# Second attention layer: two heads by one quarter of the own tokens in each score block

## What was changed

A block holds two heads by one quarter of the own tokens (64 rows each), so a quarter needs just 128, 256, 384 or 512 keys: 10 blocks for two heads. Units are lists of pieces (chunk, pair, quarter, column); there are 41: 10 for each of the first three chunks and 11 for the last. The bias table has one part for each quarter, with the odd head's slope folded in. Queries and keys of later chunks are projected two units sooner, the split queries lie in other buffers, the second chunk's keys are stacked ahead of its queries, and the bias table, larger now, is loaded later. The diff, cut to its core:

```diff
-        q1_h, q1_l = aT_h[:, 2:4, OWN:SEQ], aT_l[:, 2:4, OWN:SEQ]
+        q1_h, q1_l = pT_all[:, 3072:3584], tables[:, 768:1280].bitcast(f32r)
...
-        UNITS = 3 * H1 // 2
-        CU = UNITS // CH
-        GU = UNITS * GR // H1
-        QUERIES_AT = (3, 2, 2)
+        COUPLE = [[(0, 3, 0)], [(0, 2, 0), (0, 0, 3 * P)], [(0, 1, 0), (1, 1, 2 * P)],
+                  [(1, 3, 0)], [(1, 2, 0), (1, 0, 3 * P)]]
+        PIECES = [[(c, 2 * a + r, t, at) for r, t, at in unit]
+                  for c in range(CH - 1) for a in range(PAIRS // 2) for unit in COUPLE]
+        CU, GU = len(PIECES) // (CH - 1), len(COUPLE)
+        LAST_UNIT = len(PIECES)
+        PIECES += [[(CH - 1, r, 1, 0), (CH - 1, r + 1, 1, 2 * P)] for r in (0, 2)]
+        PIECES += [[(CH - 1, r, 0, r * P) for r in range(PAIRS)]]
+        LATE_UNIT = len(PIECES)
+        PIECES += [[(CH - 1, r, t, 0)] for r in range(PAIRS) for t in (3, 2)]
+        UNITS = len(PIECES)
+        QUERIES_AT = (1, 1, 1)
+        KEYS_AT = {6: (0,), 7: (1,), 8: (2,), 9: (3,)}
...
-                ahead = 1 if c < 2 else PAIRS
+                ahead = 1 if c == 0 else PAIRS
...
-            sp.dma_start(rel_t[:, :], rel).then_inc(s_rel, 16)
             load_bias(0, 0)
             for name, _, _ in LOADS[4:LOAD_NO["value1"] + 1]:
                 load(name)
+                if name == "q4":
+                    sp.dma_start(rel_t[:, :], rel).then_inc(s_rel, 16)
...
-                for H, which, cols in heads_of(u):
-                    last = nc.tensor.matmul(SC[u % 3][:, cols],
-                                            q_stack[c % 2][0:3 * PR, r, H % 2, which * P:(which + 1) * P],
-                                            k_stack[c % 2][0:3 * PR, r, 0:YK if which else XK], start=True, stop=True)
+                for c, r, t, at in PIECES[u]:
+                    if (c, r) not in stacked:
+                        stacked.add((c, r))
+                        pe.wait_ge(s1_stack[c % 2][r], 96 * (c // 2 + 1))
+                    last = nc.tensor.matmul(SC[u % 3][:, at:at + KEYS[t]], q_stack[c % 2][0:3 * PR, r, t * P:(t + 1) * P],
+                                            k_stack[c % 2][0:3 * PR, r, 0:KEYS[t]], start=True, stop=True)
...
-                for j in range(4):
+                for j in range(width_of(u) // P):
...
-            for u in range(3):
-                l1_scores(u)
+            l1_scores(0)
+            l1_scores(1)
             l1_queries(1, range(HC))
+            l1_scores(2)
...
-                if k == (6 if c < CH - 1 else 3) and c > 0:
+                if k == (4 if c < CH - 1 else 3) and c > 0:
                     l1_out_transposes(c - 1)
...
-                if k >= 8 and c + 2 < CH:
-                    l1_keys(c + 2, range(k - 8, k - 7))
+                if k in KEYS_AT and c + 2 < CH:
+                    l1_keys(c + 2, KEYS_AT[k])
...
-                nc.vector.tensor_tensor(
-                    nat[:, which, heads.start * D1:heads.stop * D1].rearrange("p w (h d) -> p w h d", d=D1),
-                    O[g % 2][:, :].rearrange("p (w h d) -> p w h d", w=w, h=per)[:, :, :, 0:D1],
-                    recips1[:, which, heads].unsqueeze(3).to_broadcast([P, w, per, D1]), ALU.mult).then_inc(s1_nat, 1)
+                for e in range(2):
+                    rows, odd = slice(64 * e, 64 * e + 64), slice(e * D1, (e + 1) * D1)
+                    out_bank = O[g % 2][rows, :].rearrange("p (w b r d) -> p w b r d", w=w, b=2, r=per)
+                    by = recips1[rows, tiles, pairs].rearrange("p (w b) r -> p w b r", b=2)
+                    for b in range(2):
+                        to = nat[64 * b:64 * b + 64, tiles.start // 2:tiles.start // 2 + w, :] \
+                            .rearrange("p w (r f) -> p w r f", f=PR)[:, :, pairs, odd]
+                        last = nc.vector.tensor_tensor(
+                            to, out_bank[:, :, b, :, odd],
+                            by[:, :, b, :].unsqueeze(3).to_broadcast([64, w, per, D1]), ALU.mult)
+                last.then_inc(s1_nat, 1)
...
-    for q, keys in zip(own_positions(order), (XK, YK)):
-        r = order[None, :keys] - q[:, None]
-        rel.append(np.where(r <= 0, r, -BIG))
+    for t, keys in enumerate(KEYS):
+        q = own_positions(order)[t // 2][t % 2 * QT:(t % 2 + 1) * QT]
+        r = (order[None, :keys] - q[:, None]).astype(np.float32)
+        rel.append(np.concatenate([np.where(r <= 0, r * by, -BIG) for by in (np.float32(1), BASE)]))
```

More of the change, by code:

```diff
@@ L31 @@
 OWN = SEQ // SHARE
-XK, YK = 2 * P, 4 * P
-ROW = XK + YK
+QT = OWN // TT
+KEYS = [(t + 1) * P for t in range(TT)]
+REL_AT = [sum(KEYS[:t]) for t in range(TT)]
+ROW = sum(KEYS)
 LAYERS = 2
@@ L47 @@
 SLOPES = ((2.0 ** (-2.0 ** (-(np.log2(H1) - 3)))) ** np.arange(1, H1 + 1, dtype=np.float32)).astype(np.float32)
+BASE = SLOPES[1] / SLOPES[0]
 LOAD_NO = {name: m for m, (name, _, _) in enumerate(LOADS)}
@@ L87, in build @@
         battn_t = sb("battn_t", [P, 8])
-        negmax = sb("negmax", [P, 8])
+        negmax = sb("negmax", [P, 16])
         sums = sb("sums", [P, 8])
         recips = sb("recips", [P, 8])
-        sums1 = sb("sums1", [P, 2, H1])
-        recips1 = sb("recips1", [P, 2, H1])
+        sums1 = sb("sums1", [P, TT, H1 // 2])
+        recips1 = sb("recips1", [P, TT, H1 // 2])
         stats = sb("stats", [P, 2, 6])
@@ L120, in build @@
               tuple(pT_all[:, a:a + SEQ].rearrange("p (a k) -> p a k", a=2) for a in (2048, 2048 + SEQ)))
-        q1_h, q1_l = aT_h[:, 2:4, OWN:SEQ], aT_l[:, 2:4, OWN:SEQ]
+        q1_h, q1_l = pT_all[:, 3072:3584], tables[:, 768:1280].bitcast(f32r)
         k_stack = tuple(b[:, :, :, :].rearrange("p l b k -> p (l b) k") for b in (k_hl, q_hl))
-        q_stack = (v_hl[:, :, :, :, :].rearrange("p b l (e t) d -> p (b l) e (t d)", e=2),
-                   pT_all[:, 0:2048].rearrange("p (r e q) -> p r e q", r=PAIRS, e=2))
+        q_stack = (v_hl[:, :, :, :, :].rearrange("p b l t d -> p (b l) (t d)"),
+                   pT_all[:, 0:2048].rearrange("p (r q) -> p r q", r=PAIRS))
         bank = [ctx.enter_context(nc.psum_tensor(f"bank{i}", [P, 512], f32)) for i in range(8)]
@@ L239, in build, with of_head @@
         XT_BANK, UP_BANK, GT_BANK, DOWN_BANK = ((PJ, O[0]), T), bank[1:3], ((PJ, bank[0]), T), O
+        def of_head(part, e):
+            return part.rearrange("p (t e s) -> p t e s", e=2, s=QT)[:, :, e, :]
         def after(eng, s, count):
@@ L261, in slope, with group_of, chunk_of, width_of @@
             return float(SLOPES[H])
-        UNITS = 3 * H1 // 2
-        CU = UNITS // CH
-        GU = UNITS * GR // H1
-        QUERIES_AT = (3, 2, 2)
+        COUPLE = [[(0, 3, 0)], [(0, 2, 0), (0, 0, 3 * P)], [(0, 1, 0), (1, 1, 2 * P)],
[11 more added lines that the diff above has]
+        KEYS_AT = {6: (0,), 7: (1,), 8: (2,), 9: (3,)}
         GROUPS1 = H1 // GR
         RING = 4
-        LAST_UNIT = UNITS - CU
-        LAST_HEAD = H1 - HPC
+        def group_of(u):
+            return u // GU if u < LAST_UNIT else GROUPS1 - 2 + (u >= LATE_UNIT)
         def group_end(g):
[L279 to L290, removed]
+            return {GROUPS1 - 2: LATE_UNIT, GROUPS1 - 1: UNITS}.get(g, GU * (g + 1))
+        def chunk_of(u):
+            c = min(u // CU, CH - 1)
+            return c, u - c * CU
+        def width_of(u):
+            return sum(KEYS[t] for _, _, t, _ in PIECES[u])
         block = ctx.enter_context(nc.Block())
@@ L317, in move @@
                         to, rows = slice(PR * i, PR * (i + 1)), slice(PR * r, PR * (r + 1))
-                        sp.dma_start(word(dst[to, r]), word(part[rows, :, :])).then_inc(s1_stack[c % 2][r], 16)
+                        sp.dma_start(word(dst[to, r]), word(part[rows])).then_inc(s1_stack[c % 2][r], 16)
                 k_h1, k_l1 = k1[c % 2]
@@ L795, in l1_queries @@
                     last.then_inc(s1_qproj, 1)
+            stacked = set()
             def l1_scores(u):
[L799 to L802, removed]
                 if u == 0:
@@ L831, in l1_pv @@
                     pe.wait_ge(s1_v, TT)
-                g = u // GU if u < LAST_UNIT else GROUPS1 - 2 + (u >= LAST_UNIT + PAIRS)
+                g = group_of(u)
                 if g == 0 or u == group_end(g - 1):
                     after(pe, s1_nat, g - 1)
[L836 to L842, removed]
+                for c, r, t, at in PIECES[u]:
+                    to = (t * 2 + r % 2 if g < GROUPS1 - 2 else t % 2 * PAIRS + r) * PV
+                    H = c * HPC + 2 * r
+                    for j in range(t + 1):
+                        last = nc.tensor.matmul(O[g % 2][:, to:to + PV], pT1[:, u % 3, at + j * P:at + (j + 1) * P],
+                                                v1[:, j, H * D1:H * D1 + PV], start=j == 0, stop=j == t)
                 last.then_inc(s1_pv, 1)
@@ L887, in own_transposes @@
                 if i == 1:
-                    pe.wait_ge(s1_pT[0], UNITS // 2)
+                    pe.wait_ge(s1_pT[0], (UNITS + 1) // 2)
```

(81 more changed lines are left out.)

## What the kernel has to compute

```python
qkv = hidden_states @ w_attn + b_attn
q, k, v = jnp.split(qkv, 3, axis=-1)          # 32 heads of 16
scores = jnp.einsum('bqhd,bkhd->bhqk', q, k) / 16
bias = slopes[:, None, None] * rel[None, :, :]  # rel = key - query position
scores = jnp.where(causal[None, None], scores + bias[None], -jnp.inf)
attn = jax.nn.softmax(scores, axis=-1)
out = jnp.einsum('bhqk,bkhd->bqhd', attn, v).reshape(B, S, HIDDEN)
return out @ w_proj + b_proj
```

## The kernel as it stood

| what | value |
|---|---|
| median of 3 runs | 583.15 us (581.3 to 584.97) |
| the profiled execution's own time | 588.23 us |
| its span, slowest core (core 2) | 586.1 us (573.8 to 586.1 over the cores) |
| TensorE (PE) busy over the span | 541.2 us, 92% |
| VectorE, ScalarE busy over the span | 437.7 us (75%), 277.5 us (47%) |
| 480 to 500 us: PE, VectorE, ScalarE busy | 19.81, 10.83, 11.98 us of 20 |
| 520 to 540 us: PE, VectorE, ScalarE busy | 19.68, 14.56, 15.24 us of 20 |
| granted TensorE clock, 400 to 560 us | 1.00 of full speed |

### One profiled run, no edit

How to read it: one execution, slowest core, us unless ns; L and a number is a source line. 1 busy time by engine, 2 the same in 40 slices (tenths; PEclk the granted TensorE clock), 3 DMA queues, 4 the chain that set the end, 5 groups by cost and what they waited for, 6 DMA issues and landing times.

```text
span 586.1 us, 9589 instructions; the slowest of 8 cores (573.8 to 586.1 us)
## 1 busy us (share of the span) xinstructions
PE 541.2 (92%) x3184; PEld 475.6 (81%) x3184; DVE 437.7 (75%) x1099; ACT 277.5 (47%) x708; POOL 283.8 (48%) x468
## 2 busy tenths in 40 slices
PE   4778699999999999999899999979997999999994
PEld 2667688888888888788788788767986889999983
DVE  3588888867867868788878888857978475677675
ACT  4455553644454545366366366331211485677320
POOL 0678978434731940862840740794766033560010
PEclk9898888888888888999999999979999999999999
DMA  6462221120320211112120130141030265442000
GB/s 182 135 218 92 89 92 66 60 72 13 98 72 1 90 39 53 57 52 72 55 92 1 43 103 0 39 128 68 20 140 6 65 174 154 97 138 77 2 0 36
DMA packets 19631, 43.80 MB, mean 75 GB/s; under 512 B 3328, under 2 KB 8064, under 8 KB 19456
## 3 DMA queue, kind: packets, MB, share of 16 engines
q1 hardware_dynamic: 19584, 43.21, 23.9%
HBM read 36.38 MB, written 0.52 MB: 63 GB/s over the span
## 4 chain that ended last, share of the span: by engine, by line
PE 60%; DVE 25%; ACT 5%; issue 4%; DMA 3%; SPq 2%; DVEq 0%; ACTq 0%
PE bank L459 15%; PE bank L460 15%; PE bank L461 15%; PE bank L841 5%; DVE probs L1337 5%; PE bank L597 3%; DVE probs L1322 3%; PE bank L822 3%; DVE work L1301 2%; DVE work L1300 2%; ACT probs L1058 2%; DVE work L1299 2%; ACT work L1018 2%; PE bank L809 1%; DVE pT_hl L1278 1%
## 5 line engine op out<-in xcount | busy, mean ns | idle before, releaser
L394 POOL CAST wq_h<-stage 128x256 fp32r<-128x256 f32 x88 | 42.2, 479 | 119.9 <-PE bank L461 112.9
L1018 ACT ACTIVATE work<-bank 64x512 f32<-64x512 f32 (+1 forms) x112 | 66.5, 593 | 56.5 <-PE bank L461 31.8
L1058 ACT ACTIVATE probs<-probs,negmax 128x256 f32<-128x256 f32 (+1 forms) x128 | 60.5, 475 | 53.2 <-DVE negmax L1322 51.3
L459 PE MATMUL bank<-xT_h,wq_h 128*128 128x512 f32 (+1 forms) x200 | 74.5, 372 | 5.1 <-DVE wq_l L1278 3.4
L396 POOL TENSOR_TENSOR wo_l<-stage,wo_h 128x256 fp32r<-128x256 f32 x96 | 72.3, 753 | 7.7
L396 POOL TENSOR_TENSOR wq_l<-stage,wq_h 128x256 fp32r<-128x256 f32 x88 | 71.3, 810 | 7.0
L461 PE MATMUL bank<-xT_h,wq_l 128*128 128x512 f32 (+1 forms) x200 | 73.6, 368 | 0.0
L460 PE MATMUL bank<-xT_l,wq_h 128*128 128x512 f32 (+1 forms) x200 | 73.6, 368 | 0.0
L459 PE MATMUL bank<-wo_h,aT_h 128*128 128x512 f32 x152 | 64.2, 422 | 1.5 <-DVE aT_l L1278 1.5
L460 PE MATMUL bank<-wo_l,aT_h 128*128 128x512 f32 x152 | 62.2, 409 | 0.0
L461 PE MATMUL bank<-wo_h,aT_l 128*128 128x512 f32 x152 | 62.2, 409 | 0.0
(11 more groups left out here) (144 smaller groups left out, 1451.1 us busy)
## 6 DMA issues: line engine op xcount, KB each, us to landing
stage<-in_w_q SPq DMA_DIRECT2D x16, 512.0 KB, 3.7
stage<-in_w_o SPq DMA_DIRECT2D x16, 512.0 KB, 3.5
stage<-in_w_kv SPq DMA_DIRECT2D x16, 256.0 KB, 2.9
stage<-in_w_down SPq DMA_DIRECT2D x4, 512.0 KB, 4.2
q_hl<-pT_hl SPq DMA_DIRECT2D x24, 64.0 KB, 2.0
probs<-in_xT SPq DMA_DIRECT2D x4, 256.0 KB, 7.0
xn<-in_x SPq DMA_DIRECT2D x1, 1024.0 KB, 8.2
stage<-in_w_up0a SPq DMA_DIRECT2D x2, 512.0 KB, 4.0
```

What stands on the lines that cost most here:

```text
L394: nc.gpsimd.tensor_copy(w_h[key][:, piece], raw).then_inc(s_high, 1)
L459: nc.tensor.matmul(out_ap, ah, bh, start=first, stop=False, skip_group_check=skip)
L1018: return nc.scalar.activation(dst, src, ACT.Copy)
L1058: nc.scalar.activation(probs[:, h % 2, i, lo:256], probs[:, h % 2, i, lo:256], ACT.Exp, bias=negmax[:, col:col + 1], scale=-1.0, accum_out ...
```

## Expected

The prediction took TensorE to set the pace in the second attention, with stalls for the stacking queue: 583.2 - 11.6 + 7 + 4 + 0.5 = about 583 us. It predicted 582 us, 574 to 588.

## Measured

The edit cost 2.7% of the run time.

The changed kernel takes 601.18 us (median of 5 runs, 600.26 at the lowest), where the kernel before takes 584.97 us on the same chip; the ratio is 1.027, with a 95% interval of 1.022 to 1.033. The changed kernel is slower, by about 16 us. The forecast was 582 us, 574 to 588.

A forecast was written before the change was run, and what follows sets the result against it.

The forecast's parts named there:

- TensorE sets the pace, and 32 blocks fewer are worth 11.6 us: Second attention layer: units follow at TensorE's 1.5 us pitch; 32 fewer blocks save 10.3 us, fewer score columns 1.3 us.
- The copies are issued one by one and come too late: some 7 us ahead of the second chunk and 4 us in the last: Stacking queue, 24 DMAs per eight heads, 0.64 us apart: stalls of about 7 us (second eight heads) and 4 us (last).
- 13.4 less 8.5 us: Last eight heads: last query copy lands 13.4 us after the split begins, all pairs wanted some 8.5 us later.
- The reason given for the first wait: Second eight heads: four key pairs go first, 9 issues, 5.8 us later; TensorE comes about 3 us sooner; 1.5 us off.
- The sum: 583.2 - 11.6 + 7 + 4 + 0.5: Whole kernel: 583.2 us less 11.6 saved, plus stalls of 7 and 4 and 0.5 at the end, about 583 us.
- 0.5 us at the end for the normalising in four pieces: End of the second attention: four normalising pieces on VectorE instead of one add an estimated 0.5 us.
- The strongest way to be slower: both waits 4 us longer and ScalarE late, 590 us: Both queue stalls some 4 us longer and two-piece units making ScalarE late: 590 us; slower by over 1% had 0.16.
- The range, 574 to 588 us: Whole kernel's time around 582 us; faster by over 1% 0.28, within 1% 0.56, slower by over 1% 0.16.

## Afterwards

### Why the prediction was wrong

The main cause of the 16 us is that TensorE waits for stacked queries and keys (high and low parts that 24 DMAs for each chunk of eight heads lay side by side before the scores), which one queue issues too late, and that its clock falls after these waits. The stage from the first scores to the last value product grew from 93.0 to 106.4 us on the mean of the cores. The waits for copies grew from 1.6 to 11.0 us. The time at 1.2 GHz instead of 2.4 GHz grew from 2.1 to 35.8 us, which costs about 15 us more. Both together outweigh the 11 us of work that the change does take away.

- *TensorE sets the pace, and 32 blocks fewer are worth 11.6 us.* Right. With only two of the three parts of each query and key stacked (one product is left out of the scores), but the same matmuls, the cores without low clock went from first scores to last value product in 82.0 to 83.1 us, where the kernel before takes 90.8 to 92.9 us on such cores. TensorE's busy time there fell from 89.1 to 78.1 us: 11.0 us.
- *The copies are issued one by one and come too late: some 7 us ahead of the second chunk and 4 us in the last.* Right in size. The cores that reach the second chunk at full clock wait 7.2 us there on the mean, and the last chunk has 4.3 us (though the prediction's own figures for it, 13.4 less 8.5 us, make 4.9). That the mean of all waits, 11.0 us, is just the sum of the two is luck: four cores come late to the second chunk and wait 0 to 2.4 us there, and 1.2 and 1.3 us in the first and third chunk were not foreseen. The reason given for the first wait was too narrow. It was put down to four pairs of keys going ahead of the queries, but with the second chunk's keys put back between its queries the cores still waited 4.2 us there, the sum of the waits was 11.7 us, and the kernel took 599.9 us. What is too long is the row of issues between the splitting of a chunk's keys and its first scores: 15 before its first pair is ready, 24 before all four are, about 0.62 us each (24 from 514.79 to 528.94 us). That is 9 to 15 us, where TensorE now works off a chunk in 10 units of 1.5 us and some projections. With two of the three parts stacked, 16 issues instead of 24, the waits fell to 2.7 us and the time to 577.5 us.
- *The sum: 583.2 - 11.6 + 7 + 4 + 0.5.* This is the step that failed. It took a wait of TensorE to cost its own length. The term left out is the clock: on core 3 the first two waits of the last chunk, 0.6 and 1.4 us, were followed within about 1 us by transposes that took 0.96 us instead of 0.60 (at 528.34 us), and from there to about 559 us the granted clock was 0.50 and a unit took 2.8 us, not 1.5. With idle matmuls in the waits, which bring no copy sooner, the time fell from 600.7 to 589.5 us and the time at the low clock from 35.8 to 4.7 us. So some 11 us of the loss hang on the clock alone, although TensorE spends more time on fillers and waits together than it did on waits. The Trainium skill, "TensorE: Matmul & The Clock Gate", section "HAM oscillation — how this bites in real kernels", describes this pattern, a wait for DMA that puts the array back to its lower clock so that the next work starts cold; this trace agrees, 1.00 before the waits and 0.50 behind them, after waits shorter than those of the page's example.
- Put together on the stage's means: the waits add 9.4 us. TensorE's busy time rose from 89.9 to 93.8 us, though the same work takes 78.1 us at full clock (89.1 before). So the low clock stretches it by 15.7 us, against 0.8 before. That gives 93.0 - 11.0 + 9.4 + 14.9 = 106.3 us, where 106.4 was measured.
- *0.5 us at the end for the normalising in four pieces.* No row was given for it. From the last value product to the end of the span it is 30.2 us on core 4 of the kernel before and 31.0 us on cores 3 and 4 of the changed one, 0.8 us more. No run took the pieces alone.
- *The strongest way to be slower: both waits 4 us longer and ScalarE late, 590 us.* The direction was right and the mechanism was not: with fewer copies the same pieces on ScalarE and VectorE did not hold the units back (82.0 us on a core with clock 1.00).
- *The range, 574 to 588 us.* Its top was the waits at their own length with little added. The core that the prediction was read from (core 2) had a clock of 1.00 through the whole stage and no wait ahead of the second chunk. The other seven cores of the same trace waited there for 0.8 to 3.0 us, and four of them had 3.4 to 6.8 us at the low clock beside it. These rows could have put a price on a wait before the change was made.
- The slowest of the eight cores counts, and they spread. Waits run from 5.2 to 15.2 us and the time at the low clock from 20.5 to 51.2 us, and a core with more of the one need not have more of the other (6.7 and 51.2 us on core 0, 13.2 and 20.5 us on core 5): a core whose clock has fallen comes later to the next chunk and finds more of its copies landed. The stage took 102.1 to 111.9 us, before 90.8 to 95.9 us.

Left open: why the first pairs of the first chunk already cost some cores their clock (0.25, 0.5 and 0.7 us of waits on core 3, then 0.50) and others not, with nearly the same waits. Also open is how much of the wait ahead of the second chunk comes from two weight loads of 512 KB that go out on the same queue just ahead of its copies: with the second chunk's keys put back, the copy that ended this wait took 4.0 to 7.2 us to land on the eight cores, where most later ones took 2.0.

### What to carry to other kernels

When work is taken off the engine that sets the pace, list what else must be ready once per stage and does not shrink, here 24 DMA issues per chunk, and count it against the new, shorter stage. A wait of a few microseconds on TensorE is to be priced with the stretch at 1.2 GHz that may follow it: here 9 us more of waits cost about 24. Look for such waits on every core of the trace before, not on the slowest alone. Read the granted clock beside the busy share, since at half clock TensorE looked fully busy, and test the clock's part by filling the wait with idle matmuls, which gave 11 us back here.

### What was not expected of the hardware

- On core 3 the clock fell after waits of 0.6 and 1.4 us, before the 3.1 us one, and stayed at 0.50 for some 30 us, though TensorE shows no idle time from 540 to 550 us. On core 4 it was back at 1.00 after about 20 us, from 519 to 540 us.
- A matmul that contracts 64 rows between matmuls of 128 rows costs: the unit went from 1.50 to 1.90 us, and TensorE was busy 90.7 us in the stage where the same scores with 96 rows took 78.1. The Trainium skill, "TensorEngine Tiling (Array Packing)", section "Key Properties", says that changing the tiling mode drains the engine; the 0.18 us more ahead of the 64-row scores and the 0.12 us more behind them would fit a drain, but no run here shows that one causes them.
